# One activation table set for exp and ln, and the last key chunk in fp32 behind its query projection

## The chip, the cores and the metric

The kernel runs on all eight cores of one Trainium2 chip. Each core computes one of the eight images on its own, without traffic between cores; all run the same program. The metric is the device time of the slowest core, in microseconds (us).

## What is computed

Cut to what matters, for one image x of 256 channels and 128*128 positions (N = 16384):

```
x = x + L0(gn(x));  x = x + L1(gn(x))        # gn: mean and variance over groups of 8 channels
L0: q, k, v = split(qkv_w @ x)               # 4 heads of 32, 128 rows each
    q = softmax(q, over the 32 of a head) * 32**-0.5;  k = softmax(k, over all N);  v = v / N
    context = k @ v.T per head;  y = conv_w @ (context.T @ q) + conv_b
    y = (y - mean(y)) * rsqrt(var(y) + eps) * gamma + beta       # over all N
L1: hid = silu(mean over N of x @ w_se1.T);  w_b = w_conv + (hid @ w_se_out.T) reshaped
    out = w_b @ x
```

## The kernel before

A core keeps its image in SBUF as x_sb, in NCH = 32 chunks of 512 positions and two channel halves (h). fp32 values are multiplied as a rounded high part and a low part (type fp32r), three products for one (PARTS); the high part is a copy on ACT, the low part a subtraction on POOL or DVE.

**First statistics.** While the image arrives, DVE and ACT sum it up. TensorE (`group` matmuls, L641 to L651) averages over groups. DVE adds epsilon (L932), POOL raises to the power -0.5 into RR (L383), ACT and DVE fold RR into the query and key weights `wqk` (L498, L937). The `warm` matmuls (L638) multiply the identity into a bank that nobody reads, between these waits.

**Key loop.** For each chunk g TensorE projects keys and queries (L661), transposes the exponentials of the keys (`transpose_k`), the queries (`transpose_q`) and the normalised queries back (`transpose_back`, L699), multiplies the keys' exponentials with the image in token layout (`product_S`, L709 to L711, high and low parts) and adds up the query Gram matrix (L718). DVE: running maximum of the keys (`maximum_k`, L950), shift of the queries by their maximum (`shift_q`, L962 and L967), sums (`sums_q`, L973 and L977), low part of the exponentials (`low_e`, L988) and `accumulate` (L983), which rescales `acc` by `alpha` and adds the product. ACT: the exponentials, the high parts and the copies out of PSUM. POOL: `low_tokens` (L388), scaling of the queries (L396), their low part (L401). SP loads tokens and spills the transposed queries to `q_dram`. Each engine runs its instructions in the order in which they are written; semaphores (`wait_ge`) tie them together. The steps of a chunk are spread over three rounds of the loop, and the loop has one round more (NCH + 1) for the rest of the last chunk.

**End of the loop.** `acc` is transposed (L758) and scaled to sT, multiplied by the value weights (L768, `ctx`), normalised with the sum of the exponentials (column C of `acc`) and the value bias (`vbias`, L752, copied at L572), masked to heads (L1017), multiplied by the output weights (L774, MT). The mean and the variance of y come from MT and the Gram matrix (L794 to L801), POOL raises to the power again (L422) and multiplies by gamma into A (L423), in the middle of its low part of pair 1.

**First mixing.** 16 pairs of chunks; the queries come back from `q_dram`, ACT (even pairs from 4 on, and pairs 0 to 2) or POOL (odd ones) makes the high part (`mix_high`, L576 and L407), POOL the low part (`mix_low`, L417), TensorE multiplies (L784), DVE adds to x_sb (L1050), ACT squares (L596) with a sum for the second statistics.

**Second statistics and second mixing.** TensorE averages the sums (L813 to L826), DVE adds epsilon (L1067), POOL raises to the power (L450) and multiplies (L451), TensorE, ACT and DVE compute the hidden layer (L832, L620, L1071 to L1076), TensorE the image's weights (L840), and the second mixing (L862) runs over the 32 chunks and stores.

## Time and profile before

| | us |
|---|---|
| median of 3 runs | 431.21 (430.25 to 432.33) |
| the profiled execution | 432.02 |
| its span on the slowest core, 5 | 430.2 |
| its spans on cores 0 to 7 | 428.4, 429.4, 429.0, 429.8, 429.7, 430.2, 427.9, 429.5 |
| TensorE busy | 370.3 (86%) |
| DVE, ACT, POOL busy | 319.8, 274.7, 271.5 |

The span goes from the first to the last instruction of a core; the execution's own time has some 2 us around it. Busy time counts all stages together; where a stage begins and what it waits for has to be read in the time line.

### The profile page before, as it was taken

To read this page: it belongs to the slowest core of one execution; us is meant where nothing else is said; L and a number is where in the kernel's file an instruction comes from. 1 tells how busy PE (TensorE), PEld (TensorE's weight loads), DVE (VectorE), ACT (ScalarE), POOL (GpSimd) and SP (SyncE) were. 2 spreads that over 40 slices of the span, in tenths; PEclk is the share of its full clock that TensorE was granted. 3 is DMA by queue.
4 is the path that set the end of the run, shared out by engine and by line. 5 is a ranking of instruction groups with operands and counts; after the bars stand their busy time and mean duration, and the time that the engine had idled before them with its cause. 6 is when DMAs were issued, how large, how long until landed. Compare 5 with 4: busy or idle time off the path is not lost.

```text
span 430.2 us, 6158 instructions; the slowest of 8 cores (427.9 to 430.2 us)
## 1 busy us (share of the span) xinstructions
PE 370.3 (86%) x2068; PEld 320.8 (75%) x2068; DVE 319.8 (74%) x531; ACT 274.7 (64%) x482; POOL 271.5 (63%) x192
## 2 busy tenths in 40 slices
PE   0000089999999999999999999999999999999997
PEld 0000077799988999889998897788887888888886
DVE  3678664988888888888888875888854667676664
ACT  1200625999999999999999985798962434444331
POOL 2400011998888988998888988999944443343431
PEclk9999979999999999999999999888889888888888
DMA  7999966245444554344444467796820443434435
GB/s 213 320 341 338 333 194 141 78 146 145 127 120 124 148 144 110 139 123 148 146 116 132 123 164 227 204 292 160 208 67 20 188 184 146 189 155 167 176 146 197
DMA packets 24928, 73.57 MB, mean 171 GB/s; under 512 B 2624, under 2 KB 3008, under 8 KB 24640
## 3 DMA queue, kind: packets, MB, share of 16 engines
q1 hardware_dynamic: 24896, 73.17, 54.2%
q8 instruction: 17, 0.28, 0.3%
q14 instruction: 15, 0.12, 0.1%
HBM read 47.99 MB, written 26.21 MB: 172 GB/s over the span
## 4 chain that ended last, share of the span: by engine, by line
PE 81%; SPq 8%; DMA 4%; DVE 2%; POOL 2%; ACT 1%; issue 1%; DVEq 0%; ACTq 0%; POOLq 0%
PE PS L862 23%; PE PS L661 20%; PE PS L784 12%; SPq L252 8%; PE PS L679 6%; DMA x_sb<-x 4%; PE PS L709 3%; PE PS L718 3%; PE PS L710 3%; PE PS L711 3%; PE PS L699 3%; PE PS L638 1%; PE PS L840 1%; POOL qhl L401 1%; POOL xt_hl L388 1%
## 5 line engine op out<-in xcount | busy, mean ns | idle before, releaser
L661 PE MATMUL PS<-xhl,wqk 128*128 128x512 f32 x384 | 105.8, 412 | 0.0
L862 PE MATMUL PS<-xhl,e_hl 128*128 128x512 f32 (+1 forms) x378 | 97.1, 426 | 0.0
L862 PEld LDWEIGHTS PS<-xhl,e_hl 128*128 128x128 f32 x378 | 80.7, 216 | 16.2
L458 POOL TENSOR_TENSOR xhl<-x_sb,xhl 128x512 fp32r<-128x512 f32 x32 | 41.1, 1287 | 59.2 <-ACT xhl L616 57.3
L661 PEld LDWEIGHTS PS<-xhl,wqk 128*128 128x128 f32 x384 | 68.3, 191 | 11.6
L388 POOL TENSOR_TENSOR xt_hl<-xt,xt_hl 128x1024 fp32r<-128x1024 f32 x32 | 70.5, 2203 | 8.8 <-ACT xt_hl L525 8.8
L616 ACT ACTIVATE xhl<-x_sb 128x512 fp32r<-128x512 f32 x62 | 39.0, 631 | 56.8 <-PE PS L862 56.8
L396 POOL TENSOR_TENSOR work<-work,bn 128x512 f32<-128x512 f32 x32 | 58.4, 1825 | 22.1 <-DVE bn L977 22.1
L1096 DVE SCALAR_TENSOR_TENSOR x_sb<-PS,sm,x_sb 128x512 f32<-128x512 f32 (+1 forms) x65 | 48.0, 743 | 31.1 <-PE PS L862 30.0
L1050 DVE SCALAR_TENSOR_TENSOR x_sb<-PS,sm,x_sb 128x1024 f32<-128x1024 f32 x32 | 41.1, 1284 | 9.7 <-PE PS L784 9.5
L641 PE MATMUL PS<-sm,group 128*128 128x2 f32 x2 | 0.6, 348 | 52.7 <-DVE sm L908 52.7
L899 DVE BATCH_NORM_STATS2 bn<-x_sb 128x6 f32<-128x512 f32 x56 | 35.1, 682 | 14.4 <-DMA x_sb<-x 14.2
L525 ACT ACTIVATE xt_hl<-xt 128x1024 fp32r<-128x1024 f32 x32 | 33.9, 1061 | 13.9 <-PE PS L711 13.8
L401 POOL TENSOR_TENSOR qhl<-work,qhl 128x512 fp32r<-128x512 f32 x32 | 41.4, 1295 | 0.7 <-ACT qhl L541 0.7
L641 PEld LDWEIGHTS PS<-sm,group 128*128 128x128 f32 x2 | 0.5, 310 | 52.7 <-issue 52.7
L596 ACT ACTIVATE wide<-x_sb,sm 128x1024 bf16<-128x1024 f32 x32 | 36.3, 1137 | 4.8 <-DVE x_sb L1050 4.7
L882 DVE TENSOR_TENSOR xhl<-x_sb,xhl 128x1024 fp32r<-128x1024 f32 x30 | 35.4, 1179 | 3.0 <-ACT xhl L478 3.0
L709 PE MATMUL PS<-xt_hl,e_hl 128*128 128x258 f32 x128 | 36.4, 284 | 0.3 <-DVE e_hl L988 0.2
L710 PE MATMUL PS<-xt_hl,e_hl 128*128 128x256 f32 x128 | 36.1, 282 | 0.0
L711 PE MATMUL PS<-xt_hl,e_hl 128*128 128x258 f32 x128 | 35.9, 280 | 0.0
L679 PE MATMUL PS<-ident,work 128*128 128x128 f32 x256 | 33.2, 272 | 0.6 <-DVE work L967 0.6
L478 ACT ACTIVATE xhl<-x_sb 128x1024 fp32r<-128x1024 f32 x32 | 33.3, 1042 | 0.0
(199 smaller groups left out, 730.9 us busy)
## 6 DMA issues: line engine op xcount, KB each, us to landing
xt<-x_tok SPq DMA_DIRECT2D x32, 512.0 KB, 4.6
x<-x_sb SPq DMA_DIRECT2D x31, 512.0 KB, 2.6
x_sb<-x SPq DMA_DIRECT2D x12, 1024.0 KB, 21.7
q_dram<-work SPq DMA_DIRECT2D x32, 256.0 KB, 2.6
work<-q_dram SPq DMA_DIRECT2D x9, 512.0 KB, 4.8
x_sb<-x SPq DMA_DIRECT2D x7, 512.0 KB, 19.9
xt<-q_dram SPq DMA_DIRECT2D x7, 512.0 KB, 4.6
work<-se_w SPq DMA_DIRECT2D x4, 512.0 KB, 7.5
```

The costliest lines, as they stand in the source:

```text
L388: gp.tensor_tensor(xt_hl[:, :, S1C:S1C + C], xt_v[:, g % 2, :, :], xt_hl[:, :, 0:C].bitcast(F32), ALU.subtract).then_inc(xtl_ready, 1)
L396: gp.tensor_tensor(q4, q4, qinv[:, u, :].rearrange("p (t e) -> p t e", e=HEADS)[:, :, :, None] .to_broadcast([P, NT, HEADS, DH]), ALU.mult ...
L401: gp.tensor_tensor(qhl_tok[:, u, :, 1, :], q_tok[:, u, :, :], qhl_tok[:, u, :, 0, :].bitcast(F32), ALU.subtract).then_inc(ql_ready, 1)
L458: gp.tensor_tensor(xhl[:, b, 1, h, :], x_sb[:, n, h, :], xhl[:, b, 0, h, :].bitcast(F32), ALU.subtract).then_inc(x1l_pool, 1)
L661: last = mm(dst, wqk[:, a, h, w * HID:(w + 1) * HID], xhl[:, g % 2, b, h, :], start=(n == 0), stop=(n == len(PARTS) * NH - 1))
L679: last = transpose(dst[:, t * P:(t + 1) * P], src[:, t * P:(t + 1) * P], ident[:, :])
L709: mm(ps_S, e_hl[:, t, 0, :], high, start=(t == 0), stop=False)
L710: mm(ps_S[:, 0:C], e_hl[:, t, 0, :], low, start=False, stop=False)
L711: last = mm(ps_S, e_hl[:, t, 1, :], high, start=False, stop=(t == NT - 1))
L784: last = mm(mix_ring[n % 2 * NH + h][:, c, :], MThl[:, a, h * P:(h + 1) * P], q_pairs[n][:, c, b, :], start=(m == 0), stop=(m == len(PARTS ...
L862: last = mm(final(n, o, cols), WS[:, a, h, o * P:(o + 1) * P], parts[:, b, h, cols], start=(h == 0 and m == 0), stop=(h == NH - 1 and m == ...
L1096: v_.scalar_tensor_tensor(x_sb[:, n, o, cols], final(n, o, cols), DD[:, o:o + 1], x_sb[:, n, o, cols], ALU.add, ALU.add).then_inc(ring_use ...
```

## The change

The kernel writes the load of one activation table set (number 6) itself, at the start of ACT's program, and computes the three powers -0.5 as exp(-0.5 ln(x)) on ACT, with the epsilon as a bias (`eps`) or already in. The `powers` tile and POOL's three power instructions go, and DVE's two instructions that added epsilon; the products with gamma (A) and with DEV1 (DV) move from POOL to DVE.

The last chunk (31) leaves the loop. Its query projection and the copy of it stand in front of its key projection. The exponentials of its keys, after their transpose, are copied whole to `e_tok` in fp32 and multiplied with the tokens as they are, in fp32 (four matmuls); the same is done for its part of the Gram matrix (four fp32 matmuls). So chunk 31 has no high and low parts of tokens, of the keys' exponentials and of the queries. The sum of its exponentials comes from the activation itself (`k_sum`); ACT adds the rescaled column of `acc` to it, writes it on a diagonal (`z_diag`), and TensorE adds the value bias times that diagonal into the context, so that DVE needs one instruction for the context. The value bias itself is computed in round 0 of the loop.

After it: `copy_qT` of chunk 31 stands behind MT, `mix_high(1)` behind the high part of MT, the variance ahead of the mean on TensorE. The low part of pair 1 is one instruction. The last addition of the first mixing and its square are cut in two chunks. Fillers (`warm`): 3 more behind the last chunk's first half and 4 for 3 behind the means, 3 for 6 behind the variance, none at the loop's end, and 4 of 8 fewer in the second statistics. `high_mixed(1)` stands behind the hidden exponential. On SP, the loads of pairs 2 and 3 wait for the last product.

Cut to its core:

```
+LN_EXP_SET = 6
...
+        e_tok = e_k[:, NCH % 2, :].rearrange("p (t c) -> p t c", t=NT)
...
+        z_diag = gram[:, HID:2 * HID]
...
-            sp.wait_ge(xtl_ready, NCH)
+            sp.wait_ge(S_ps, NCH)
             load_queries(2)
+            load_queries(3)
             spill(NCH - 2)
-            sp.wait_ge(eT_ps, NCH)
-            load_queries(3)
-            sp.wait_ge(ql_ready, NCH)
+            sp.wait_ge(gram_ps, NCH)
             sp.wait_ge(qT_ps, NCH)
             load_queries(4)
...
-            pool.wait_ge(xgvar_ready, 1)
-            gp.tensor_tensor(RR, S1, powers[:, :], ALU.pow).then_inc(xdev_ready, 1)
...
+            for g in range(NCH - 2):
+                scale_q(g)
+                low_tokens(g + 1)
+                low_q(g)
+            scale_q(NCH - 2)
+            low_q(NCH - 2)
+            scale_q(NCH - 1)
...
-                for c in ((0, 1), (1, 2)) if n == 1 else ((0, 2),):
-                    gp.tensor_tensor(q_pairs[n][:, c[0]:c[1], 1, :], q_raw[n][:, c[0]:c[1], :],
-                                     q_pairs[n][:, c[0]:c[1], 0, :].bitcast(F32), ALU.subtract).then_inc(mixl_ready, 1)
-                    if n == 1 and c[0] == 0:
-                        pool.wait_ge(vec_in, 16)
-                        pool.wait_ge(yvar_ready, 1)
-                        step(gp.tensor_tensor(RS, VB, powers[:, :], ALU.pow))
-                        gp.tensor_tensor(A, RS, vecs[:, 1, :], ALU.mult).then_inc(a_ready, 1)
+                gp.tensor_tensor(q_pairs[n][:, :, 1, :], q_raw[n],
+                                 q_pairs[n][:, :, 0, :].bitcast(F32), ALU.subtract).then_inc(mixl_ready, 1)
...
-            pool.wait_ge(gvar1_ready, 1)
-            step(gp.tensor_tensor(R1, S1, powers[:, :], ALU.pow))
-            gp.tensor_tensor(DV, DEV1, R1, ALU.mult).then_inc(dev1_ready, 1)
...
+            sc.add_instruction(mybir.InstLoadActFuncSet(name=nc.get_next_instruction_name(), act_func_set_id=LN_EXP_SET,
+                                                        ins=[], outs=[]))
...
+            act.wait_ge(xgvar_ps, 1)
+            sc.activation(S1, ps_gvar, ACT.Ln, scale=1.0 / (MORE + 1.0), bias=eps[:, 0:1]).then_inc(xlog_ready, 1)
+            act.wait_ge(xlog_ready, 1)
+            sc.activation(RR, S1, ACT.Exp, scale=-0.5).then_inc(xdev_ready, 1)
...
-                sc.activation(e_k[:, u, :], ps_k[u], ACT.Exp, bias=shifts[:, (g + 1) % 3, 0:1]).then_inc(ek_ready, 1)
+                sc.activation(e_k[:, u, :], ps_k[u], ACT.Exp, bias=shifts[:, (g + 1) % 3, 0:1],
+                              accum_out=k_sum[:, :] if g == NCH - 1 else None).then_inc(ek_ready, 1)
...
+                    act.wait_ge(vbias_ps, 1)
+                    sc.activation(vbias[:, :], ps_vbias, ACT.Copy).then_inc(vbias_ready, 1)
...
-            act.wait_ge(vbias_ps, 1)
-            sc.activation(vbias[:, :], ps_vbias, ACT.Copy).then_inc(vbias_ready, 1)
+            copy_eT(NCH - 2)
+            high_q(NCH - 3)
+            exp_q(NCH - 2)
+            copy_qc(NCH - 1)
+            exp_k(NCH - 1)
+            act.wait_ge(eT_ps, NCH)
+            sc.activation(e_tok, ps_eT.rearrange("p (t c) -> p t c", t=NT), ACT.Copy).then_inc(etok_ready, 1)
+            rescale(NCH - 1)
+            copy_qT(NCH - 3)
+            high_q(NCH - 2)
+            exp_q(NCH - 1)
+            last_alpha = alpha[:, (NCH - 1) % 2:(NCH - 1) % 2 + 1]
+            act.wait_ge(acc_done, NCH - 1)
+            act.wait_ge(alpha_ready, NCH)
+            sc.activation(k_sum[:, :], acc[:, C:C + 1], ACT.Identity, scale=last_alpha, bias=k_sum[:, 0:1]).then_inc(ksum_ready, 1)
+            act.wait_ge(ksum_ready, 1)
+            sc.activation(z_diag, ident[:, :], ACT.Copy, scale=k_sum[:, 0:1]).then_inc(zdiag_ready, 1)
...
-            high_q(NCH - 1)
...
-            copy_qT(NCH - 1)
-            mix_high(1)
+            copy_qT(NCH - 2)
...
+            copy_qT(NCH - 1)
             sc.activation(MThl[:, 0, :], ps_mt, ACT.Copy).then_inc(mth_ready, 1)
+            mix_high(1)
+            act.wait_ge(yvar_ready, 1)
+            sc.activation(RS, VB, ACT.Ln).then_inc(ylog_ready, 1)
+            act.wait_ge(ylog_ready, 1)
+            sc.activation(RS, RS, ACT.Exp, scale=-0.5).then_inc(ypow_ready, 1)
...
+            act.wait_ge(sq_done, NH * (PAIRS - 1))
+            for c, col in enumerate((sq_cols[PAIRS - 1][:, 1:2], sq_half)):
+                act.wait_ge(ring_used, NH * PAIRS + c)
+                sc.activation(scratch[1][:, c, :], x_sb[:, NCH - 2 + c, 1, :], ACT.Square,
+                              scale=float(N) ** -0.5, bias=NB[:, 1:2], accum_out=col).then_inc(sq_done, 1)
+            act.wait_ge(gvar1_ps, 1)
+            sc.activation(S1, ps_gvar1, ACT.Ln, bias=eps[:, 0:1]).then_inc(log1_ready, 1)
+            act.wait_ge(log1_ready, 1)
+            sc.activation(R1, S1, ACT.Exp, scale=-0.5).then_inc(r1_ready, 1)
+            act.wait_ge(r1_ready, 1)
...
-            high_mixed(1)
             act.wait_ge(hidden_ps, 1)
             sc.activation(hid[:, 0:1], ps_hid, ACT.Exp, scale=-1.0).then_inc(hidden_exp, 1)
+            high_mixed(1)
...
             warm(9)
+            pe.wait_ge(x_last[0], 16)
+            warm(3)
             pe.wait_ge(xstat_ready, 1)
             mm(ps_gmean, group[:, :], mv[:, 1, :, 0], start=False, stop=True).then_inc(xmean_ps, 1)
-            warm(3)
+            warm(4)
...
-            warm(6)
...
+            warm(3)
...
+            transpose_k(NCH - 2)
+            pe.wait_ge(xl_ready, NCH)
+            product_q(NCH - 1)
+            product_k(NCH - 1)
+            transpose_back(NCH - 3)
+            transpose_q(NCH - 1)
+            gram_matrix(NCH - 3)
+            product_S(NCH - 2)
             transpose_k(NCH - 1)
+            pe.wait_ge(etok_ready, 1)
+            pe.wait_ge(xt_in[(NCH - 1) % 2], 16 * (NCH // 2))
+            pe.wait_ge(acc_done, NCH - 1)
+            for t in range(NT):
+                ins = mm(ps_S[:, 0:C], e_tok[:, t, :], xt_v[:, (NCH - 1) % 2, t, :], start=(t == 0), stop=(t == NT - 1))
+            ins.then_inc(S_ps, 1)
             transpose_back(NCH - 2)
-            warm(6)
-            pe.wait_ge(spread_ready, 1)
-            for h in range(NH):
-                ins = mm(ps_vbias, spread[:, h, :], wT[:, h, 2 * HID:3 * HID], start=(h == 0), stop=(h == NH - 1))
-            ins.then_inc(vbias_ps, 1)
-            product_S(NCH - 1)
-            gram_matrix(NCH - 2)
+            pe.wait_ge(q_shift, NCH)
             pe.wait_ge(acc_done, NCH)
             for h in range(NH):
                 ins = transpose(ps_sT[h], acc[:, h * P:(h + 1) * P], ident[:, :])
             ins.then_inc(sT_ps, 1)
-            transpose_back(NCH - 1)
+            gram_matrix(NCH - 2)
             pe.wait_ge(vbias_ready, 1)
-            warm(1)
+            pe.wait_ge(zdiag_ready, 1)
+            mm(ps_ctx, z_diag, vbias[:, :], start=True, stop=False)
             pe.wait_ge(sT_act, 1)
             pe.wait_ge(sT_dve, 1)
             for h in range(NH):
-                ins = mm(ps_ctx, sT[:, h, :], wT[:, h, 2 * HID:3 * HID], start=(h == 0), stop=(h == NH - 1))
+                ins = mm(ps_ctx, sT[:, h, :], wT[:, h, 2 * HID:3 * HID], start=False, stop=(h == NH - 1))
             ins.then_inc(ctx_ps, 1)
-            gram_matrix(NCH - 1)
-            warm(1)
+            pe.wait_ge(qn_ready, NCH)
+            for t in range(NT):
+                last_q = q_tok[:, (NCH - 1) % 2, t, :]
+                ins = mm(ps_gram[:, 0:HID], last_q, last_q, start=False, stop=(t == NT - 1))
+            ins.then_inc(gram_ps, 1)
             pe.wait_ge(wc_in, 16)
             pe.wait_ge(ctxm_ready, 1)
             mm(ps_mt, ctxm[:, :], convT[:, :], start=True, stop=True).then_inc(mt_ps, 1)
+            transpose_back(NCH - 1)
...
-            warm(3, ring[3])
             pe.wait_ge(sqs_ready, 1)
             mm(ps_gvar1, group[:, :], SQS, start=False, stop=False)
+            warm(1, ring[3])
             for n in range(PAIRS - 2, PAIRS):
                 pe.wait_ge(sq_done, NH * (n + 1))
-                ins = mm(ps_gvar1, group[:, :], sq_cols[n], start=False, stop=(n == PAIRS - 1))
-            ins.then_inc(gvar1_ps, 1)
-            warm(5, ring[3])
+                mm(ps_gvar1, group[:, :], sq_cols[n], start=False, stop=False)
+            pe.wait_ge(sq_done, MIXED)
+            mm(ps_gvar1[:, 1:2], group[:, :], sq_half, start=False, stop=True).then_inc(gvar1_ps, 1)
+            warm(3, ring[3])
...
-            dve.wait_ge(xgvar_ps, 1)
-            v_.tensor_scalar(S1, ps_gvar, 1.0 / (MORE + 1.0), EPS, ALU.mult, ALU.add).then_inc(xgvar_ready, 1)
+            dve.wait_ge(xdev_ready, 1)
...
+            low_e(NCH - 2)
+            maximum_k(NCH - 1)
+            sums_q(NCH - 2)
...
+            v_.tensor_reduce(qm4, q4, axis=AXX, op=ALU.max)
...
+            v_.tensor_tensor(q_sb[:, (NCH - 1) % 2, :, :].rearrange("p (t e) d -> p t e d", e=HEADS), q4,
+                             qm4[:, :, :, None].to_broadcast([P, NT, HEADS, DH]), ALU.subtract).then_inc(q_shift, 1)
+            accumulate(NCH - 2)
+            sums_q(NCH - 1)
+            dve.wait_ge(S_ps, NCH)
+            dve.wait_ge(alpha_ready, NCH)
+            last_alpha = alpha[:, (NCH - 1) % 2:(NCH - 1) % 2 + 1]
+            v_.scalar_tensor_tensor(acc[:, 0:C], acc[:, 0:C], last_alpha, ps_S[:, 0:C], ALU.mult, ALU.add).then_inc(acc_done, 1)
+            dve.wait_ge(ksum_ready, 1)
+            v_.reciprocal(sinv[:, :], k_sum[:, :])
             dve.wait_ge(sT_ps, 1)
             v_.tensor_scalar(sT[:, 1, :], ps_sT[1], RR[:, 1:2], None, ALU.mult).then_inc(sT_dve, 1)
-            dve.wait_ge(vbias_ready, 1)
+            dve.drain()
             dve.wait_ge(ctx_ps, 1)
-            v_.scalar_tensor_tensor(ps_ctxm, ps_ctx, sinv[:, 0:1], vbias[:, :], ALU.mult, ALU.add)
-            dve.drain()
-            v_.tensor_tensor(ctxm[:, :], ps_ctxm, headmask[:, :], ALU.mult).then_inc(ctxm_ready, 1)
+            v_.scalar_tensor_tensor(ctxm[:, :], ps_ctx, sinv[:, 0:1], headmask[:, :], ALU.mult, ALU.mult).then_inc(ctxm_ready, 1)
...
+            dve.wait_ge(ypow_ready, 1)
+            v_.tensor_tensor(A, RS, vecs[:, 1, :], ALU.mult).then_inc(a_ready, 1)
...
+            n = PAIRS - 1
+            for h, c in ((0, slice(0, 2)), (1, slice(0, 1)), (1, slice(1, 2))):
...
+            dve.wait_ge(r1_ready, 1)
+            v_.tensor_tensor(DV, DEV1, R1, ALU.mult).then_inc(dev1_ready, 1)
```

TensorE's order in the first statistics, up to the projections of chunks 0 and 1 (first matmul: fillers). Before:

```order
L638 MATMUL PS<-ident 128x128 x9
L645 MATMUL PS<-mv,group 128x2
L638 MATMUL PS<-ident 128x128 x3
L649 MATMUL PS<-sm,group 128x2 x2
L638 MATMUL PS<-ident 128x128 x6
L661 MATMUL PS<-xhl,wqk 128x512 x6
L732 MATMUL PS<-sm,wide 128x1 x2
L661 MATMUL PS<-xhl,wqk 128x512 x12
```

and now:

```order
L682 MATMUL PS<-ident 128x128 x12
L691 MATMUL PS<-mv,group 128x2
L682 MATMUL PS<-ident 128x128 x4
L695 MATMUL PS<-sm,group 128x2 x2
L682 MATMUL PS<-ident 128x128 x3
L707 MATMUL PS<-xhl,wqk 128x512 x6
L780 MATMUL PS<-sm,wide 128x1 x2
L707 MATMUL PS<-xhl,wqk 128x512 x6
L791 MATMUL PS<-wide,bn 128x128 x2
L707 MATMUL PS<-xhl,wqk 128x512 x6
```

The fillers are 12, 4 and 3 instead of 9, 3 and 6, and the value bias (L791) stands between the projections.

ACT's order at the end of the key loop, before from the copy of chunk 31's transposed exponentials (L519), now from the exponential of chunk 30's queries (L544) on. Before:

```order
L519 ACTIVATE e_hl<-PS 128x4x128
L541 ACTIVATE qhl<-work 128x4x128
L535 ACTIVATE work<-work 128x512
L547 ACTIVATE work,bn<-PS 128x512
L572 ACTIVATE vbias<-PS 128x128
L576 ACTIVATE xhl<-xt 128x2x512
L541 ACTIVATE qhl<-work 128x4x128
L583 ACTIVATE wide<-PS,sm 128x128
L547 ACTIVATE work,bn<-PS 128x512
L576 ACTIVATE xt_hl<-work 128x2x512
L588 ACTIVATE MT<-PS 128x256
L589 ACTIVATE wqk<-PS 128x256
```

and now:

```order
L544 ACTIVATE work<-work 128x512
L540 ACTIVATE work<-PS,qbias 128x512
L514 ACTIVATE work,k_sum<-PS,shifts 128x512
L589 ACTIVATE work<-PS 128x512
L521 ACTIVATE alpha<-shifts 128x1
L556 ACTIVATE work,bn<-PS 128x512
L550 ACTIVATE qhl<-work 128x4x128
L544 ACTIVATE work<-work 128x512
L597 ACTIVATE k_sum<-acc,k_sum,alpha 128x1
L599 ACTIVATE gram<-ident,k_sum 128x128
L603 ACTIVATE xhl<-xt 128x2x512
L608 ACTIVATE wide<-PS,sm 128x128
```

The query copy (L540) stands ahead of the key exponential (L514); the fp32 copy (L589), the rescaling, copy_qT(29) and high_q(30) stand between it and the last exponential of the queries (L544).

DVE's order at the same place, before from the accumulate of chunk 30 on, now from the low part of chunk 30's exponentials, up to the reciprocal of the key sums. Before:

```order
L983 SCALAR_TENSOR_TENSOR acc<-acc,alpha,PS 128x258
L962 TENSOR_REDUCE qm<-PS 128x16
L967 TENSOR_TENSOR work<-PS,qm 128x512
L988 TENSOR_TENSOR e_hl<-PS,e_hl 128x4x128
L973 TENSOR_REDUCE qsum<-work 128x16
L977 RECIPROCAL bn<-qsum 128x16
L983 SCALAR_TENSOR_TENSOR acc<-acc,alpha,PS 128x258
L1010 RECIPROCAL sinv<-acc 128x1
```

and now:

```order
L1055 TENSOR_TENSOR e_hl<-PS,e_hl 128x4x128
L1017 TENSOR_REDUCE shifts<-PS 128x1
L1021 TENSOR_REDUCE shifts<-shifts 128x1
L1040 TENSOR_REDUCE qsum<-work 128x16
L1044 RECIPROCAL bn<-qsum 128x16
L1082 TENSOR_REDUCE qm<-PS 128x16
L1086 TENSOR_TENSOR work<-PS,qm 128x512
L1050 SCALAR_TENSOR_TENSOR acc<-acc,alpha,PS 128x258
L1040 TENSOR_REDUCE qsum<-work 128x16
L1044 RECIPROCAL bn<-qsum 128x16
L1093 SCALAR_TENSOR_TENSOR acc<-acc,alpha,PS 128x256
L1095 RECIPROCAL sinv<-k_sum 128x1
```

The low part of chunk 31's exponentials is gone, and both accumulates stand behind the sums.

TensorE's order in the second statistics, from the copies of w_conv to the hidden layer. Before:

```order
L818 MATMUL PS<-w1T,ident 128x256 x2
L820 MATMUL PS<-sm,group 128x2
L638 MATMUL PS<-ident 128x128 x3
L823 MATMUL PS<-sm,group 128x2
L826 MATMUL PS<-convT,group 128x2 x2
L638 MATMUL PS<-ident 128x128 x5
L832 MATMUL PS<-sm,gram 128x1 x2
```

and now:

```order
L885 MATMUL PS<-w1T,ident 128x256 x2
L887 MATMUL PS<-sm,group 128x2
L889 MATMUL PS<-sm,group 128x2
L682 MATMUL PS<-ident 128x128
L893 MATMUL PS<-convT,group 128x2 x2
L895 MATMUL PS<-convT,group 128x1
L682 MATMUL PS<-ident 128x128 x3
L900 MATMUL PS<-sm,gram 128x1 x2
```

Two fillers fewer stand ahead of the square sums and two fewer behind them, and a matmul of one column (L895) is new.

## Rows read from the trace of the kernel before

**Rows 1.** The page: clock in 40 slices, chain by engine, one kind of load.
```profile
PEclk9999979999999999999999999888889888888888
...
PE 81%; SPq 8%; DMA 4%; DVE 2%; POOL 2%; ACT 1%; issue 1%; DVEq 0%; ACTq 0%; POOLq 0%
...
xt<-q_dram SPq DMA_DIRECT2D x7, 512.0 KB, 4.6
```
**Rows 2.** Time line, core 5, joint 1: start us, us, engine, line, operation [idle before].
```profile
58.62 0.38 PE L645 MATMUL PS<-mv,group 128*128 128x2 f32 x2 [1.80 <-DVE mv L915]
...
60.92 0.16 DVE L932 TENSOR_SCALAR sm<-PS 128x2 f32<-128x2 f32 x1 [0.72 <-PE PS L649]
...
61.92 1.28 ACT L498 ACTIVATE wqk<-wide,sm 128x128 fp32r<-128x128 f32 x4 [9.42 <-POOL sm L383]
...
63.30 2.91 PE L661 MATMUL PS<-xhl,wqk 128*128 128x512 f32 x6
...
66.25 0.69 DVE L950 TENSOR_REDUCE shifts<-PS 128x1 f32<-128x512 f32 x1 [2.14 <-PE PS L661]
```
**Rows 3.** Time line, core 1, the same place.
```profile
59.10 0.38 PE L645 MATMUL PS<-mv,group 128*128 128x2 f32 x2 [1.26 <-DVE mv L915]
...
61.13 0.16 DVE L932 TENSOR_SCALAR sm<-PS 128x2 f32<-128x2 f32 x1 [0.46 <-PE PS L649]
...
65.45 0.69 DVE L950 TENSOR_REDUCE shifts<-PS 128x1 f32<-128x512 f32 x1 [1.12 <-PE PS L661]
```
**Rows 4.** Time line, core 0, the same place.
```profile
61.29 0.16 DVE L932 TENSOR_SCALAR sm<-PS 128x2 f32<-128x2 f32 x1 [0.31 <-PE PS L649]
...
64.51 0.69 DVE L950 TENSOR_REDUCE shifts<-PS 128x1 f32<-128x512 f32 x1
```
**Rows 5.** Core 5, 60 to 66 us: busy PE, PEld, DVE, ACT, POOL, granted clock, DMA.
```profile
60.00:66.00 6.00, 6.00 (x22) 5.43 (x23) 2.02 (x10) 2.23 (x5) 2.50 (x2) 0.50 1.00 255
```
**Rows 6.** Time line, core 5, end of the key loop to mixing.
```profile
249.84 1.64 PE L661 MATMUL PS<-xhl,wqk 128*128 128x512 f32 x6
...
256.11 0.60 ACT L519 ACTIVATE e_hl<-PS 128x512 fp32r<-128x512 f32 x1 [0.22 <-PE PS L679]
...
257.90 0.69 DVE L973 TENSOR_REDUCE qsum<-work 128x16 f32<-128x512 f32 x1
...
258.34 0.27 ACT L572 ACTIVATE vbias<-PS 128x128 f32<-128x128 f32 x1
...
258.66 0.25 DVE L977 RECIPROCAL bn<-qsum 128x16 f32<-128x16 f32 x1
...
259.96 0.48 DVE L983 SCALAR_TENSOR_TENSOR acc<-acc,alpha,PS 128x258 f32<-128x258 f32 x1 [1.04 <-PE PS L711]
...
263.27 0.60 PE L774 MATMUL PS<-convT,ctxm 128*128 128x256 f32 x2
...
266.10 3.05 PE L784 MATMUL PS<-xhl,wqk 128*128 128x512 f32 x12
...
268.94 2.40 POOL L417 TENSOR_TENSOR qhl<-xt,qhl 128x1024 fp32r<-128x1024 f32 x1
```
**Rows 7.** Time line, core 5, second statistics.
```profile
318.22 1.06 PE L638 MATMUL PS<-ident 128*128 128x128 f32 x6
318.54 0.19 ACT L596 ACTIVATION_READ_ACCUMULATOR wide<-x_sb,sm 128x1 f32 x1
...
319.26 0.59 PE L826 MATMUL PS<-convT,group 128*128 128x2 f32 x4
...
320.12 0.72 POOL L450 TENSOR_TENSOR sm<-sm,powers 128x2 f32<-128x2 f32 x1 [3.81 <-DVE sm L1067]
...
321.26 0.47 PE L832 MATMUL PS<-sm,gram 128*128 128x1 f32 x3 [0.20 <-POOL sm L451]
```
**Rows 8.** ACT's groups up to 76 us (the table load), and its small exponential.
```profile
L471 ACT ACT_TABLE_LOAD x1 | 1.3, 1283 | 4.2 <-POOLq L361 4.2
...
321.88 0.17 ACT L620 ACTIVATE convT<-PS 128x1 f32<-128x1 f32 x1 [2.12 <-PE PS L832]
```

121 lines of the change are left out of this document (68 added, 53 removed).

## The prediction

> **What bounds the kernel now.** I read the page's chain and clock row first, then the time line of the three joints that the change touches: before the key loop, at its end, and between the two mixing stages. In the chain TensorE holds 81% of the span [rows 1], so what counts is when TensorE starts a stage and how long it waits between stages. The key loop runs at a granted clock near 1.0, most of the mixing stages at 0.8 (page, in tenths) [rows 1]; the change shortens neither of them inside, so I price only the joints.
>
> *Joint 1, first statistics to first projection.* On core 5, the slowest, DVE scales the group variance at 60.92, ACT starts the scaled weights at 61.92 and the first key maximum starts at 66.25: 5.33 us from the first [rows 2]. The same stretch takes 4.32 us on core 1 and 3.22 us on core 0 [rows 3, 4]. The work is identical; on core 5 the granted clock is 0.50 through it, that is 1.2 GHz [rows 5], and the six matmuls of the projection last 2.91 us [rows 2]. Ahead of that TensorE had stood idle 1.80 us before its matmul on the means on core 5 and 1.26 us on core 1 [rows 2, 3]. So the slowest core loses up to 5.33-3.22=2.11 us here to the clock.
>
> *Joint 2, end of the key loop to mixing.* TensorE starts the last key projection at 249.84 and the first mixing matmul at 266.10. POOL is nearly full behind it: its low part for pair 2 starts at 268.94, and the pairs after that queue up there [rows 6].
>
> *Joint 3, second statistics.* The last square sum is read by 318.54+0.19=318.73, but TensorE's fillers run from 318.22 for 1.06 us, so the last sums start only at 319.26 and end at 319.85. DVE's added epsilon, POOL's power (0.72) and a product follow, and the hidden layer starts at 321.26 [rows 7].
>
> **Part by part, against the profiled run of 432.02 us (span 430.2). The median of the runs is 431.21, 0.8 lower, and the same difference is taken from it.**
>
> *Powers by Ln and Exp on ACT.* Joint 1: from DVE's start to ACT's weights is 1.00 us, of which DVE 0.16 [rows 2] and POOL's power about 0.72, the same form as in [rows 7]. ACT's small Exp takes 0.17 [rows 8]; two of them and two hand-overs of 0.07 or so give about 0.5. The Ln also reads a bias column, so I count a gain of 0.45, between 0.2 (each step twice as long) and 0.55. Joint 3: 319.85 to 321.26 is 1.41. Out go DVE's add with its hand-over (0.27, from 319.85 to the power at 320.12) and the power (0.72); in come 0.34 and a hand-over of 0.1: 0.86, gain 0.55. Joint 2: the power there becomes two ACT steps; it feeds DVE's first additions, and DVE catches up on TensorE in that stage, so nothing by itself. But ACT's copy mix_high(2) is now queued behind them, see below.
>
> The order has one ACT_TABLE_LOAD, as before, and one costs 1.283 us [rows 8]. The Trainium skill (ScalarE: Activation LUTs, What ACT_TABLE_LOAD costs) puts a switch to another set at about 2.66 us with its drain; the trace agrees on the load, and no run here shows the drain. By it six switches would be about 16 us, an estimate; by the rows' one load the sum has none.
>
> *Fillers at joint 1.* Three more stand behind the wait for x_last[0], four instead of three follow the means, three instead of six the variance. Three fillers are six records; at the 1.06 us that six take in [rows 7] they leave about 0.7 of core 5's 1.80 us of idle, less than core 1's 1.26. I therefore give core 5 core 1's pace, 4.32, less the 0.45 of the powers: 3.87 instead of 5.33, gain 1.45 with the powers included. Bounds: core 0's pace (3.22-0.45, gain 2.55), or a clock as low as before with two more slow records ahead of the variance (gain 0.3).
>
> The Trainium skill (TensorE: Matmul & The Clock Gate, Part 1) says that the number of matmuls at the low level differs between runs of one kernel. The three cores agree with it; it speaks for a wide range here, not for another sum.
>
> *Value bias moved to the front.* Its two matmuls stand between the first query projection and the second key projection, and its copy (0.27 [rows 6]) stands on ACT in front of the copy high(2), on which the start of the loop hangs. Cost 0.27, bounds 0 and 0.6 (the matmuls too). At the loop's end it leaves a place where TensorE waited anyway: nothing.
>
> *The last chunk.* Both projections of chunk 31 now run back to back, queries first. Twelve such matmuls take 3.05 [rows 6], so the keys are there at 249.84+3.05=252.9. Then DVE goes through its new order: key maximum (0.69, and about 0.15 for the small one behind it), sums of query chunk 30 (0.69, reciprocal 0.25), maximum and shift of query chunk 31 (0.69 each), accumulate (0.48), with about 0.1 at four hand-overs: 256.7. On ACT the copies and exponentials of 0.6 us each that stand from transpose_k(31) on (eT at 256.1 at the earliest, rescale, copy_qT(29) with its 0.19 read, high_q(30), exp_q(31)) end near 258.6. TensorE's fp32 product, four matmuls of 256 columns, starts at about 256.8. One such takes 0.60 alone [rows 6]; four take 1.7 (overlapped) to 2.4, so it ends between 258.5 and 259.2. DVE does the sums of query 31 before the last accumulate, since they stand first in its queue: 258.65, +0.69+0.08+0.25, then 0.45 for the accumulate: 260.1. Before, it ended at 259.96+0.48=260.44 [rows 6]. So what the fp32 product saves (a POOL and a DVE low part) is mostly spent in DVE's and ACT's queues: gain 0.35. Behind it one DVE step on the context less: the output weights matmul, before at 263.27 [rows 6], starts some 0.6 earlier. The first mixing matmul however waits for copy_qT(31), now behind MT on ACT, then for the mean and the low half of MT on DVE: about 265.7 against 266.10. POOL: the low part of pair 1 needs mix_high(1), on ACT behind the high half of MT: 265.75 to 268.15 (2.40 each [rows 6]); mix_high(2), behind Ln and Exp, ends near 268.4, so the low part of pair 2 starts at 268.45 instead of 268.94. TensorE's start says 0.4, POOL's 0.5; I take 0.5. Bounds: 0.5 lost if ACT's queue is longer than I add up, and 3.4 gained if only TensorE's own work, some 13 us from 249.84, counted. I stay near the first, as every step of it has a row of this place.
>
> *SP's queue.* The loads of pairs 2 and 3 go when the fp32 product has read the tokens (258.7); the spills of chunks 30 and 31 go 1 to 3 us later than before. Pair 2's load takes 4.6 us [rows 1] and is copied at 267.4. Hidden, with 4 us to spare.
>
> *Joint 3, the rest.* Four of six filler records between the sums go (4/6 of the 1.06 less the last one's way through the array, 0.6 us) and one small matmul for the half square comes (0.15): gain 0.45. The split of the last add and square only moves 318.73, for which TensorE doesn't wait: nothing. high_mixed(1) moves behind the hidden Exp, and has the time of the expert weights' matmuls: nothing.
>
> **Sum.** -1.45 +0.27 -0.5 -0.55 -0.45 = -2.7 us: 429.3 for the profiled run, 428.5 for the median.
>
> **Rivals.** *A, the clock stays up at joint 1 on all cores*, as on core 0: 1.1 more, 427.4. *A', it falls there as before*, since idle remains and core 1 fell too: 1.15 less, 429.6.
>
> *B, the clock falls at joint 2.* All of the old fillers there go, and waits open, about 0.9 us before the fp32 product and 1.2 us before the transposes of acc, like the idle that preceded the fall on cores 1 and 5 [rows 2, 3]. Core 5's low stretch was at least 6 us [rows 5]; 6 us of TensorE's work at half pace cost 3.0: 431.5, slower than before. It decides from 2.7 us, that is 5.4 us of low clock on the slowest core. Against it: TensorE is busy before and between these waits.
>
> *C, joint 2 opens more than I add up*, because DVE's and ACT's hand-overs are shorter: 1.5 instead of 0.5, 427.5. *D, the change doesn't keep to one table*: six loads of 1.283, 436.2; the order speaks against it.
>
> **How the numbers follow.** Forecast 0.50 (428.5, own range 427.6 to 429.4), A 0.14, A' 0.13, B 0.12, C 0.10, D 0.01. The range 426.9 to 431.4 takes in A, A', C and the lower part of B. Half a per cent, 2.2 us, is about what a measurement of this kernel can tell from no change: below 429.05 are A, C, four fifths of the forecast and a bit of A': 0.68. Above 433.4 are D and B with other terms missed too: 0.06. Within: 0.26.
>
> **What would show it.** Core 5's stretch from the variance to the first key maximum about 3.9 us after the variance is out (A 2.8, A' 5.0), with the clock beside it. ACT's Ln and Exp at about 0.2 each, one table load. From the pair of last projections to the first mixing matmul 15.9 us, acc ready 10.3 us after that pair starts, DVE waiting there for exp_q(31). The granted clock 1.00 up to mixing (B: 0.50 within it). From the last square sums to the hidden layer 0.86. The prediction is wrong if mixing starts over 1 us off, if its pairs wait for POOL, or if the clock in the mixing stages differs from before.

## The result, and the profile after

| | before | changed |
|---|---|---|
| median of 9 runs each, one chip | 430.25 (427.89 to 432.33) | 434.23 (430.28 to 437.81) |
| profiled execution | 432.02 | 434.17 |
| its span on the slowest core | 430.2 (core 5) | 432.4 (core 7) |

The ratio is 1.0095, 95% interval 1.0054 to 1.0137: the changed kernel is slower by about 1%, where 0.6% faster was forecast, and 434.23 lies outside the range. In some executions, whatever the kernel, the cores of one die show a lower granted clock and the time is some per cent longer: ratios and intervals are of the executions without this, and of the fourth chip below, where it was nearly always so, there are medians alone.

Core 7, the slowest one after, tells where the time went. The table gives when each stage starts in the two profiled executions (us from the span's start):

| core 7 | before | after | after minus before |
|---|---|---|---|
| first key maximum (DVE) | 66.72 | 63.90 | -2.82 |
| first mixing matmul | 266.44 | 270.07 | +3.63 |
| last means of the second statistics | 316.31 | 320.79 | +4.48 |
| hidden layer | 321.43 | 324.88 | +3.45 |
| expert weights | 323.18 | 327.07 | +3.89 |
| second mixing | 326.77 | 331.6 | +4.8 |
| end | 429.5 | 432.4 | +2.9 |

The first joint gives 2.8 us, where 1.45 was forecast for the slowest core. Then 6.45 us are lost between the first key maximum and the first mixing matmul, and 0.85 in the first mixing. The statistics give one back up to the hidden layer and lose 1.4 from there to the second mixing. The second mixing gives about two: its granted clock from 332 to 430 is 0.87 on core 7, 0.84 before. It is shorter on all eight cores (98.5 to 100.9 us against 102.7 to 103.7); why the chip granted more there is not shown.

The page of the changed kernel: TensorE's granted clock in 40 slices, the chain that ended last, and the DMA issues of the first queries:

```profile
PEclk9999999999999999999999996988888888889889
...
PE 79%; SPq 7%; DMA 6%; POOL 2%; DVE 2%; ACT 2%; issue 2%; DVEq 0%; ACTq 0%; POOLq 0%
...
xt<-q_dram SPq DMA_DIRECT2D x7, 512.0 KB, 4.3
```

Against [rows 1] the clock row has a 6 in slice 25, at 259 to 270 us. TensorE's share of the chain is 79% instead of 81%, and a line `DMA xt<-q_dram` has come into it. The chain of core 7, at the end of the key loop, says what that is (start, us, what):

```profile
255.39 0.33 SPq L272
...
255.83 6.22 DMA xt<-q_dram
...
262.07 0.03 ACT xhl L603
...
263.04 0.36 ACT wide L608
```

For 6.22 us the chain is one load; TensorE itself stands still for 3.94 us in the time line below. It is `load_queries(0)`, the first pair of chunks of the mixing.

**Joint 2 after.** Core 5, time line (start, us, engine, line, operation, tiles, count, idle before and what ended it):

```profile
255.27 0.59 ACT L556 ACTIVATE work<-PS 128x512 f32<-128x512 f32 x1
...
255.97 0.33 SPq L272 DMA_DIRECT2D q_dram<-work  x1
...
256.41 0.38 SPq L277 DMA_DIRECT2D xt<-q_dram  x1
...
258.50 0.41 PE L822 MATMUL PS<-ident,acc 128*128 128x128 f32 x2 [0.83 <-DVE acc L1093]
...
262.18 1.06 ACT L603 ACTIVATE xhl<-xt 128x1024 fp32r<-128x1024 f32 x1 [4.49 <-DMA xt<-q_dram]
263.14 0.35 ACT L608 ACTIVATE wide<-PS,sm 128x128 f32<-128x128 f32 x1
...
263.55 1.23 PE L831 MATMUL PS<-wide 128*128 128x128 f32 x4 [3.94 <-ACT wide L608]
...
266.27 1.06 PE L840 MATMUL PS<-convT,ctxm 128*128 128x256 f32 x2
...
270.70 1.65 PE L851 MATMUL PS<-xhl,wqk 128*128 128x512 f32 x6
```

The same things in the kernel before, on ACT and on SP:

```profile
251.95 0.60 ACT L547 ACTIVATE work<-PS 128x512 f32<-128x512 f32 x1
...
258.51 1.05 ACT L576 ACTIVATE xhl<-xt 128x1024 fp32r<-128x1024 f32 x1
```

```profile
252.66 0.33 SPq L267 DMA_DIRECT2D q_dram<-work  x1
253.10 0.38 SPq L272 DMA_DIRECT2D xt<-q_dram  x1
255.67 0.37 SPq L272 DMA_DIRECT2D work<-q_dram  x1
```

Read it backwards. The scaling of sT on ACT (L608) waits for nothing but its place: `mix_high(0)` (L603) stands ahead of it, and that waits for the load. The load stands on SP behind the spill of chunk 29 (L272), and the spill waits for `copy_qT(29)` (L556), which the change put behind the fp32 copy of the last chunk's exponentials (L589) and the rescaling, at 255.27 instead of 251.95. The whole program starts 1.77 us earlier on this core (first key maximum 64.48 against 66.25 [rows 2]), so the load is issued 5.1 us later within the key loop than before. It then takes until 262.18. The old kernel had the copy of pair 0 at 258.51, behind other work on ACT and with no wait for the load. But the margin was small: by the trace the load had landed 0.88 us before the copy on this core, and 0.3 to 1.6 us before it on the others.

**The clock behind it.** Windows of core 5 after (us, busy us of PE, PEld, DVE, ACT, POOL, granted clock, DMA share, GB/s):

```profile
250.00:258.00 8.00, 6.98 (x46) 5.98 (x44) 4.47 (x11) 4.74 (x12) 4.18 (x4) 1.00 0.08 31
258.00:264.00 6.00, 1.56 (x10) 1.40 (x11) 0.78 (x4) 1.82 (x4) 1.73 (x2) 0.86 0.83 243
264.00:270.00 6.00, 5.41 (x22) 4.22 (x21) 1.55 (x7) 2.24 (x6) 1.67 (x1) 0.57 0.50 178
```

While TensorE stands still the clock falls, and what follows runs at 0.57, near its lower level, 1.2 GHz: two small matmuls of the output weights last 1.06 us (266.27) against 0.60 in the runs below where it stayed up. This is rival B, but it follows from the wait; it is not the waits that I had seen.

### The profile page after: what moved, and what is told of

Its sections match the earlier page's. It is cut to its first block, busy times and chain, and to the rows that moved or that the text cites. A ratio compares the mean times of both kernels' runs of the same rounds, so it can differ in the third digit from the quotient of the medians.

```text
span 432.4 us, 6115 instructions; the slowest of 8 cores (425.6 to 432.4 us)
## 1 busy us (share of the span) xinstructions
PE 366.3 (85%) x2046; PEld 315.8 (73%) x2046; DVE 319.0 (74%) x530; ACT 275.3 (64%) x491; POOL 266.2 (62%) x184
## 4 chain that ended last, share of the span: by engine, by line
PE 79%; SPq 7%; DMA 6%; POOL 2%; DVE 2%; ACT 2%; issue 2%; DVEq 0%; ACTq 0%; POOLq 0%
PE PS L930 22%; PE PS L707 20%; PE PS L851 9%; SPq L257 7%; PE PS L725 6%; DMA x_sb<-x 5%; PE PS L757 3%; PE PS L758 3%; PE PS L759 3%; PE PS L766 3%; PE PS L745 3%; PE PS L682 2%; DMA xt<-q_dram 1%; PE PS L908 1%; POOL xhl L425 1%
## 5 line engine op out<-in xcount | busy, mean ns | idle before, releaser
L707 PE MATMUL PS<-xhl,wqk 128*128 128x512 f32 x384 | 104.7, 408 | 0.3 <-ACT wqk L506 0.3
L930 PE MATMUL PS<-xhl,e_hl 128*128 128x512 f32 (+1 forms) x378 | 94.0, 416 | 0.0
L930 PEld LDWEIGHTS PS<-xhl,e_hl 128*128 128x128 f32 x378 | 78.1, 209 | 15.7
L389 POOL TENSOR_TENSOR xt_hl<-xt,xt_hl 128x1024 fp32r<-128x1024 f32 x31 | 68.4, 2207 | 14.4 <-ACT xt_hl L534 14.4
L1135 DVE SCALAR_TENSOR_TENSOR x_sb<-PS,sm,x_sb 128x1024 f32<-128x1024 f32 x30 | 38.2, 1283 | 7.5 <-PE PS L851 7.0
L401 POOL TENSOR_TENSOR qhl<-work,qhl 128x512 fp32r<-128x512 f32 x31 | 40.1, 1294 | 2.2 <-ACT qhl L550 2.2
L534 ACT ACTIVATE xt_hl<-xt 128x1024 fp32r<-128x1024 f32 x31 | 32.9, 1063 | 13.4 <-PE PS L759 13.2
L950 DVE TENSOR_TENSOR xhl<-x_sb,xhl 128x1024 fp32r<-128x1024 f32 x30 | 35.4, 1180 | 3.0 <-ACT xhl L482 3.0
L627 ACT ACTIVATE wide<-x_sb,sm 128x1024 bf16<-128x1024 f32 x31 | 35.2, 1137 | 1.5 <-DVE x_sb L1135 1.0
L757 PE MATMUL PS<-xt_hl,e_hl 128*128 128x258 f32 x124 | 35.2, 284 | 0.2 <-issue 0.2
L758 PE MATMUL PS<-xt_hl,e_hl 128*128 128x256 f32 x124 | 35.0, 282 | 0.0
L759 PE MATMUL PS<-xt_hl,e_hl 128*128 128x258 f32 x124 | 34.8, 280 | 0.0
```

Source lines behind the costliest of these rows:

```text
L389: gp.tensor_tensor(xt_hl[:, :, S1C:S1C + C], xt_v[:, g % 2, :, :], xt_hl[:, :, 0:C].bitcast(F32), ALU.subtract).then_inc(xtl_ready, 1)
L401: gp.tensor_tensor(qhl_tok[:, g % 2, :, 1, :], q_tok[:, g % 2, :, :], qhl_tok[:, g % 2, :, 0, :].bitcast(F32), ALU.subtract).then_inc(ql_r ...
L707: last = mm(dst, wqk[:, a, h, w * HID:(w + 1) * HID], xhl[:, g % 2, b, h, :], start=(n == 0), stop=(n == len(PARTS) * NH - 1))
L757: mm(ps_S, e_hl[:, t, 0, :], high, start=(t == 0), stop=False)
L758: mm(ps_S[:, 0:C], e_hl[:, t, 0, :], low, start=False, stop=False)
L759: last = mm(ps_S, e_hl[:, t, 1, :], high, start=False, stop=(t == NT - 1))
```

## The experiments

The timed runs of before had medians of 417.0 us on the second and fifth chip, 417.35 on the third and 432.1 on the fourth. The second, third and fifth grant a clock near 1.0 in the mixing stages, where the first grants 0.81, so I compare within a chip. "First key maximum to mixing" below is always from the loop's first key maximum on DVE (L1017 after, L950 before) to the first mixing matmul, over the 8 cores of a profiled execution; before it is 199.7 to 199.9 on all cores, after 203.5 to 206.3.

**1. ACT's order.** The scaling goes ahead of the copy of pair 0:

```diff
-            mix_high(0)
             act.wait_ge(sT_ps, 1)
             sc.activation(sT[:, 0, :], ps_sT[0], ACT.Copy, scale=RR[:, 0:1]).then_inc(sT_act, 1)
+            mix_high(0)
```

> The changed kernel with one swap on ACT: the scaling of sT (L608) stands ahead of mix_high(0). Theory 1: in the changed kernel copy_qT(29) moved behind the fp32 copy, so SP's spill of chunk 29, and the load of pair 0 behind it, start at 256 instead of 253; the load lands at 262, and ACT sits on mix_high(0) with the scaling of sT, for which TensorE waits, queued behind. Then here TensorE is free at about 259: the product ctx starts 4 us earlier than in the changed kernel (259.5 against 263.5 on core 5), but the high part of pair 0 still waits for the load until 262, its low part until 264.6, so mixing starts at about 265 instead of 270.7, and the time falls by 4 to 6 us. Theory 2 (rival B of the prediction): the clock falls of itself since fillers are gone and waits opened; then it is still near 0.7 between 258 and 270, mixing starts at 268 or later, and the time falls by less than 2 us.

Measured: 1.0045 [1.0029, 1.0062]; first key maximum to mixing 200.0 to 202.9. The scaling came at + 194.5 on all cores, so the context went through at once. By the ratios this is some 2.8 us below the changed kernel (1.0111 and 1.0114 in run 7), less than the 4 to 6 of theory 1 and more than the 2 of theory 2. On core 7 the wait came up again two steps later:

```profile
261.89 1.06 ACT L603 ACTIVATE xhl<-xt 128x1024 fp32r<-128x1024 f32 x1 [3.36 <-DMA xt<-q_dram]
262.85 0.58 ACT L556 ACTIVATE work<-PS 128x512 f32<-128x512 f32 x1
```

```profile
263.67 0.63 PE L744 MATMUL PS<-ident,work 128*128 128x128 f32 x4 [2.99 <-ACT work L556]
```

A copy of queries stands on ACT behind `mix_high(0)`, and TensorE transposes it ahead of the next step. The wait of an engine's queue moves to whatever is next in it.

**2. The copy of chunk 29 early**, on ACT:

```diff
             exp_k(NCH - 1)
+            copy_qT(NCH - 3)
             act.wait_ge(eT_ps, NCH)
...
             rescale(NCH - 1)
-            copy_qT(NCH - 3)
```

> The changed kernel with copy_qT(29) back ahead of the fp32 copy on ACT, right behind the last key exponential. Theory 1: SP spills chunk 29 at about 253.7 and loads pair 0 at 254.1, it lands at about 259, mix_high(0) ends at 260.1, the scaling of sT follows at once: mixing starts at 266 to 267, the time falls by 4 to 5 us. Theory 2: as in the first run of this call, clock near 0.7 at 258 to 270 all the same, less than 2 us.

Measured: 1.0031 [1.0014, 1.0049]; 199.5 to 202.9, six of eight cores 199.5 to 200.3. The load is issued at 252.05 on core 5. By the ratios this is some 3.4 us below the changed kernel, where 4 to 5 were expected: the copy of pair 0 still starts when the load lands, on all eight cores, and on core 3, where it landed last, the scaling comes at + 196.1.

**3. SP's order alone.** The load of pair 0 goes ahead of the spill of chunk 29, of which it has no need:

```diff
-            for g in range(NCH - 1):
+            for g in range(NCH - 2):
...
             load_queries(0)
+            spill(NCH - 3)
```

> The changed kernel with SP's queue alone changed: the load of pair 0 stands ahead of the spill of chunk 29. ACT, DVE, POOL and TensorE keep their orders. Theory 1: the load starts at about 250.7 and lands by 256, mix_high(0) starts at 257.7 behind z_diag without a wait, sT is scaled at 259, mixing starts at 265 to 266, the granted clock stays 1.00 up to there; 5 to 6 us less than the changed kernel. This is the purest test, since only SP moves. Theory 2: no more than 2 us less.

Measured: 414.67 in the profiled execution, the only one that can be set beside the 417.0 of before; 199.8 to 199.9 on all eight cores. SP and ACT, core 5:

```profile
250.58 0.38 SPq L277 DMA_DIRECT2D xt<-q_dram  x1
```

```profile
257.47 1.04 ACT L604 ACTIVATE xhl<-xt 128x1024 fp32r<-128x1024 f32 x1
258.82 0.37 ACT L609 ACTIVATE wide<-PS,sm 128x128 f32<-128x128 f32 x1 [0.31 <-PE PS L823]
```

Nothing on ACT or TensorE was touched, and the whole loss of joint 2 is gone. The same kernel on the fourth chip:

> The changed kernel with only SP's order mended once more: the load of pair 0 ahead of the spill of chunk 29. The first time it had one undisturbed timed run (414.7) and so no ratio. Theory (the late load and what follows from it are the whole loss): 0.993 to 0.997 of the kernel before, mixing at first key maximum + 199.8 on all cores. Rival (something else in the changed kernel costs as much as the load, and the single run was luck): 0.999 or above.

Measured: 430.79 against 432.1, 0.997; 199.82 to 199.85 on all cores, as on the second chip. The total is a comparison of medians and has no interval; the start of the mixing is what repeats.

**4. The late load in the kernel before.** One wait is put in front of it:

```diff
             sp.wait_ge(xtl_ready, NCH - 1)
+            sp.wait_ge(eT_ps, NCH)
             load_queries(0)
```

> The kernel before with one wait more on SP: the load of pair 0 waits for the transposes of the last chunk's exponentials (255.9 instead of 253.1 on core 5). Here too mix_high(0) stands ahead of high_q(31) and the scaling of sT on ACT. Theory 1: the load lands near 261, ACT waits 2 to 3 us for it, TensorE's waits there open and its clock falls on some cores; mixing starts 3 to 5 us later, and the time rises by about as much, 0.7 to 1.1%. Theory 2 (the loss comes from the new orders and missing fillers): the old kernel has slack, and the time rises by less than 1 us.

Measured: 1.0067 [1.0043, 1.0092]; 200.0 to 202.7. Core 7, SP and then ACT:

```profile
257.28 0.38 SPq L272 DMA_DIRECT2D xt<-q_dram  x1
```

```profile
262.48 1.06 ACT L577 ACTIVATE xhl<-xt 128x1024 fp32r<-128x1024 f32 x1 [2.76 <-DMA xt<-q_dram]
```

One instruction issued late makes the old kernel slower, without any of the change. The load goes 3.0 us later here, against 5.1 in the changed kernel, and the time rises by 2.8 us, at the lower end of what was expected; mixing starts 0.3 to 3.0 us later, where 3 to 5 were expected. On core 7 the clock fell as well: 6.22 us from the scaling to mixing, 5.1 on the others. So a late load is by itself enough for a loss (run 4), and with the load in time the loss of joint 2 is gone (run 3).

**5. The parts by themselves, on before.** Ln and Exp instead of POOL's three powers, with one table set; the first of them:

```diff
-            gp.tensor_tensor(RR, S1, powers[:, :], ALU.pow).then_inc(xdev_ready, 1)
...
+            sc.activation(S1, ps_gvar, ACT.Ln, scale=1.0 / (MORE + 1.0), bias=eps[:, 0:1]).then_inc(xlog_ready, 1)
+            act.wait_ge(xlog_ready, 1)
+            sc.activation(RR, S1, ACT.Exp, scale=-0.5).then_inc(xdev_ready, 1)
```

> The kernel before with the powers on ACT alone: one table set, Ln and Exp at the three places, the products with gamma and DEV1 on DVE, and high_mixed(1) behind the hidden Exp; the last chunk, the fillers and the low part of pair 1 in two pieces stay. As in the prediction: 0.45 less at the first statistics and 0.55 less at the second, 0 at the first mixing: from TensorE's variance to the first key maximum 3.4 instead of 3.9 on a core whose clock holds; about 1.0 us less in all, 0.25%. Rival: TensorE's fillers cover less, so the clock falls on more cores and nothing is gained.

Measured: 416.28 and 417.15 against 417.35, too few executions for a ratio. Last means to hidden layer 4.75 instead of 5.1; the clock still fell at joint 1 on most cores (from the variance to the first maximum 3.5 us on one core, 4.6 to 6.4 on seven). The fillers of joint 1 alone:

```diff
             warm(9)
+            pe.wait_ge(x_last[0], 16)
+            warm(3)
             pe.wait_ge(xstat_ready, 1)
...
-            warm(3)
+            warm(4)
...
-            warm(6)
+            warm(3)
```

> The kernel before with the fillers of the first statistics as changed (three behind the last chunk's first half, 4 for 3, 3 for 6). Prediction's forecast: the clock holds longer, the slowest core gains 1.0 us; rival A: it holds on all cores, the stretch from the variance to the first key maximum is 3.9 us on every core instead of 3.9 to 6.4, and the slowest core gains 2 us. With the changed kernel's eight cores all at 3.4, I now expect A, and 1.5 to 2.5 us less.

Measured: 0.9949 [0.9934, 0.9965]; 3.86 to 3.88 on all cores, the granted clock 1.00 from 58 to 66. The changed kernel has 3.3 to 3.4. So 0.5 us of joint 1 is the powers', and the rest is the fillers'.

**6. The small product in PSUM.** Run 3 still needed 47.9 us from the first mixing matmul to the last means, where run 5 with the fillers alone has 46.8 at the same clock. The core 5 rows of the changed kernel, DVE and POOL:

```profile
271.35 1.27 DVE L1121 TENSOR_SCALAR sm<-sm 128x2 f32<-128x2 f32 x1
```

```profile
270.21 2.38 POOL L425 TENSOR_TENSOR xt_hl<-work,xt_hl 128x1024 fp32r<-128x1024 f32 x1 [4.54 <-ACT xt_hl L603]
```

Two numbers per partition take 1.27 us, and they end at 272.62, with POOL's subtraction (272.59). In the kernel before the same instruction takes 0.17 us. POOL has done the first half of its low part of pair 1 by then, and stands waiting for the variance, to raise it to the power. DVE and POOL, core 5 before:

```profile
265.95 0.17 DVE L1039 TENSOR_SCALAR sm<-sm 128x2 f32<-128x2 f32 x1
```

```profile
266.77 0.70 POOL L422 TENSOR_TENSOR sm<-sm,powers 128x2 f32<-128x2 f32 x1 [0.81 <-DVE sm L1043]
```

The cut in halves was not what kept the two apart. The first kernel of run 5 keeps it and takes the power away from POOL, and there the halves run through and DVE's instruction takes 1.27 to 1.29 us on all cores. Core 5 there, DVE and POOL:

```profile
265.25 1.29 DVE L1047 TENSOR_SCALAR sm<-sm 128x2 f32<-128x2 f32 x1
```

```profile
264.00 2.51 POOL L417 TENSOR_TENSOR xt_hl<-work,xt_hl 128x512 fp32r<-128x512 f32 x2
```

The first mixing is 47.0 us there, against 46.8 with the fillers alone, so the delay costs some 0.2 us in that order of the work, and 1.2 in the changed one, as the next run shows. The edit gives the instruction a PSUM operand, on top of run 3:

```diff
-            v_.tensor_tensor(D2, ps_ymean, DELTA, ALU.mult)
+            v_.tensor_tensor(ps_d2, ps_ymean, DELTA, ALU.mult)
             dve.drain()
-            v_.tensor_scalar(VAR1, D2, EPS, None, ALU.subtract)
+            v_.tensor_scalar(VAR1, ps_d2, EPS, None, ALU.subtract)
```

> The run with the load of pair 0 ahead of the spill, and one operand moved: D2, which DVE's subtraction for VAR1 reads, lies in PSUM instead of SBUF. In that run the subtraction takes 1.37 us instead of 0.17 and ends with POOL's low part of pair 1. Theory A: DVE's instruction, both of whose operands are in SBUF, waits for POOL's subtraction of 2.4 us; read from PSUM it takes 0.16, the variance is ready 1.2 us earlier, mix_high(2) and the low part of pair 2 start 1.2 us earlier, and mixing, where TensorE waits for POOL at this chip's full clock, is 0.5 to 1 us shorter. Theory B: it waits for something else of POOL's or of its own; then it stays at 1.3 us.

Measured: 0.9951 [0.9932, 0.9969] on the third chip. DVE and POOL, core 5:

```profile
264.15 0.16 DVE L1123 TENSOR_SCALAR sm<-PS 128x2 f32<-128x2 f32 x1
```

```profile
263.11 2.38 POOL L427 TENSOR_TENSOR xt_hl<-work,xt_hl 128x1024 fp32r<-128x1024 f32 x1 [2.44 <-ACT xt_hl L605]
266.24 2.41 POOL L427 TENSOR_TENSOR qhl<-xt,qhl 128x1024 fp32r<-128x1024 f32 x1 [0.75 <-ACT qhl L605]
```

It takes 0.16 us in the middle of POOL's 2.38, and first mixing matmul to last means is 46.7 to 46.8. In this run, however, the clock fell in the second statistics on five of eight cores. Core 1 there, and core 1 of run 3 on the second chip, windows as above:

```profile
312.00:318.00 6.00, 5.59 (x33) 4.99 (x31) 1.71 (x12) 3.36 (x11) 2.23 (x2) 0.71 0.02 6
```

```profile
312.00:318.00 6.00, 5.25 (x46) 4.27 (x49) 2.25 (x13) 3.90 (x11) 2.66 (x2) 1.00 0.17 57
```

From the hidden layer to the expert weights it is 2.73 on that core (1.82 in run 3), and 5.19 from there to the second mixing (3.59). The next run puts the old number of fillers there again:

```diff
-            warm(1, ring[3])
+            warm(3, ring[3])
...
-            warm(3, ring[3])
+            warm(5, ring[3])
```

> The load of pair 0 ahead, the small product on the correction's path kept in PSUM, and three and five fillers again between the last sums of the second statistics, as in the kernel before, instead of one and three. With one and three the granted clock fell there on 5 of 8 cores in the run with the operand in PSUM: up to 2.7 us from the hidden layer to the expert weights (1.8 elsewhere) and up to 5.2 from there to the second mixing (3.6 elsewhere). Theory 1 (the missing fillers let the clock fall): 1.8 and 3.6 on all cores, the stretch from the last means to the hidden layer some 0.4 longer than the 4.2 of the changed kernel, slowest core 1 to 2 us faster than with one and three fillers: 0.989 to 0.993 of the kernel before. Rival (the clock falls there for another reason, such as the gap of the wait for the second powers, which the fillers don't reach): up to 2.7 and 5.2 again, and 0.995 to 0.997.

Measured: 430.37 against 432.1, 0.996, where theory 1 had 0.989 to 0.993. The clock stays up: 1.74 and 3.60 on all cores. But last means to hidden layer is 4.8 to 5.1 instead of the 4.1 to 4.4 of run 3 on this chip. The fillers cost some 0.7 on every core, to save up to 2.5 on some. With ACT's next copy moved besides:

```diff
             mix_high(1)
+            mix_high(2)
             act.wait_ge(yvar_ready, 1)
...
-            mix_high(2)
             for n in range(PAIRS):
```

> As the last one, and ACT's copy mix_high(2) ahead of Ln and Exp, so that GpSimd's low part of pair 2 doesn't wait for the variance. With the operand in PSUM alone the low part of pair 2 starts 2.7 us behind the first mixing matmul, right behind that of pair 1. Theory 1 (GpSimd's chain of low parts is full there, so nothing is gained, and Ln and Exp come 0.5 us later, which DVE catches up): within 0.2% of the kernel without it, 46.7 us from the first mixing matmul to the last means. Rival (the start of pair 2's low part is still held by mix_high(2)): that stretch 46.3 or less, 0.3 to 0.5 us faster. Rival 2 (the powers 0.5 us later hold the ring of results): 47.0 or more.

Measured: 430.53, no different from the last (0.9964). POOL's low part of pair 2 does start right behind that of pair 1, but TensorE does not become faster by it.

**7. The wait or the clock?** The changed kernel again, on the third chip:

> The changed kernel as it is, on the chip of the experiments, where the kernel before takes 417 us at a granted clock near 1.0 in the mixing stages. Theory 1 (late load of pair 0, a stall of 4 us at the key loop's end, and a falling clock behind it): 3 to 5 us over the kernel before, and 5 to 7 us over the run with the load ahead of the spill. From the first key maximum to the first mixing matmul 203 us or more on every core, against 199.8. Theory 2 (the loss on the first chip came from its lower clock): within 1 us of the kernel before here.

Measured: 1.0114 [1.0091, 1.0137]; 203.5 to 208.5. Then the same kernel with fillers in the three waits of joint 2, first on the fourth chip:

```diff
+            warm(2)
             pe.wait_ge(etok_ready, 1)
...
+            warm(10)
             pe.wait_ge(sT_act, 1)
...
+            warm(2)
             pe.wait_ge(wc_in, 16)
```

> The changed kernel as it is (the load of pair 0 still behind the spill of chunk 29), with TensorE fillers in the three waits between the key loop and mixing: two ahead of the fp32 product, ten ahead of the wait for the scaled context rows (they hold the 3.9 us that it stands there), two ahead of the wait for the masked context. Measured so far from ACT's scaling of the context rows to the first mixing matmul: 5.1 us in the kernel before, 6.6 to 7.6 in the changed one with a granted clock of 0.57 to 0.86 there, 5.4 where the load was moved forward. Theory 1 (the late load costs 2.3 to 4.7 us, and a fallen clock 1.3 to 2.2 on top of it): the scaling itself stays as late (first key maximum + 196.8 to 199.5), but the 5.4 to 5.6 us behind it come back, so mixing starts at + 202.2 to 205 instead of 203.5 to 206.3 (208.5 in one case); the total ends some 1.5 us below the changed kernel, 1.005 to 1.009 of the kernel before. Rival (the clock falls whatever fillers stand there, since they end with the wait still open): the 6.6 to 7.6 us stay, 1.011. Rival 2 (the fillers themselves come late and push the context matmul): scaling to mixing over 5.7 at a clock of 1.0.

Measured: 435.95 against 432.1, 1.009, the scaling at + 197.0 to 200.1 and 5.73 to 5.77 from it to mixing. Without the changed kernel on the same chip this settles nothing on the total. The next three kernels ran on one chip, the fifth:

> The changed kernel as it is, beside the ones below on one chip: 1.009 to 1.012 of the kernel before by both theories (it was 1.0095 and 1.0114 on two chips), ACT's scaling at first key maximum + 196.7 to 201, 6.6 to 7.6 us from there to the first mixing matmul.

> The changed kernel with fillers in the three waits before mixing, beside the changed kernel on one chip. The first time it took 5.74 us on all cores from the scaling of the context rows to mixing, but there was no run of the changed kernel beside it, and its 435.95 stood to 432.1 as the changed kernel had stood on other chips (1.009). Theory 1 (the clock's share, 1 to 2 us of the joint, reaches the end): 1.0 to 2.0 us below the changed kernel, 1.005 to 1.009 of before. Rival (what the clock gives at joint 2 is lost again, in joint 3 or because the slowest core is one on which the load lands latest and the clock had fallen little): within 0.5 us of the changed kernel.

> The changed kernel with the load of pair 0 ahead of the spill of chunk 29 and the small product of the correction in PSUM, one and three fillers in the second statistics as in the changed kernel, beside the changed kernel. It repairs the two waits that the change opened and leaves the fillers. Theory: 0.993 to 0.997 of before, and 5 to 7 us below the changed kernel, of which 4.0 to 6.5 at joint 2 and 0.5 to 1.1 in the mixing stages. Rival (with joint 2 mended the clock falls in the second statistics often enough to take the gain): 0.998 or above.

| fifth chip | ratio to before | key maximum to ACT's scaling | scaling to mixing |
|---|---|---|---|
| before | 1 (417.01) | 194.6 to 194.8 (profile of the first chip) | 5.1 |
| changed | 1.0111 [1.0091, 1.0131] | 196.8 to 198.7 | 5.3 to 7.6 |
| changed, fillers at joint 2 | 1.0086 [1.0066, 1.0107] | 196.7 to 199.4 | 5.7 (one core 7.3) |
| load ahead, product in PSUM | 0.9935 [0.9915, 0.9956] | 194.5 (one core 195.2) | 5.4 |

Core 3, 264 to 270, of the changed kernel and of the one with fillers:

```profile
264.00:270.00 6.00, 5.40 (x25) 4.16 (x24) 1.79 (x9) 2.29 (x5) 1.46 (x2) 0.63 0.60 193
```

```profile
264.00:270.00 6.00, 5.41 (x28) 4.23 (x27) 4.08 (x11) 2.79 (x7) 2.54 (x2) 1.00 0.44 166
```

On core 3, and on seven cores of eight by the stretch to mixing, the fillers keep the clock up. On core 2, where the load landed last, they ended 2.42 us before the scaled rows were ready; TensorE stood idle again, and the clock from 264 to 270 is 0.77. In all they bring 0.25% of 417, about 1.0 us; the two intervals overlap, so this gain is not clear of noise. Mending the load and the operand brings 1.8%, 7.3 us, and there the intervals are far apart. Of these 7.3 the fallen clock at joint 2 has about one, and DVE's wait for POOL about one (47.9 against 46.7 in run 6). That leaves some 5 for the late load by subtraction. The trace shows the scaling 2.3 to 4.3 us late in this execution; the rest was not taken apart. The forecasts were 1.0 to 2.0 us for the fillers and 5 to 7 for the mended kernel.

## Why the prediction was wrong, by its own steps

**The step that failed is "SP's queue".** It looked at the loads of pairs 2 and 3, the spills of chunks 30 and 31 and pair 2's copy, and ended "Hidden, with 4 us to spare". The list of ACT's work in "The last chunk" even had `copy_qT(29)` in its new place, behind eT and the rescale. What I did not do was to follow it off ACT: the spill of chunk 29 waits for this copy, and the load of pair 0 stands behind the spill on SP. Nor did I price `mix_high(0)` as a wait: it was taken as a copy of 1 us in front of the scaling, as before. The load is 4.6 us [rows 1] and had come 0.3 to 1.6 us before its copy; issued 5.1 us later, it holds ACT, which holds the scaling, which holds TensorE. Of the two halves the load's place weighs more: with the scaling moved ahead (run 1) joint 2 is still up to 3 us longer than before, and with the load in time (run 3) the order on ACT costs nothing. Joint 2 stood in the sum with -0.5; measured is +3.7 to +6.5 from the first key maximum to mixing.

**The last chunk otherwise.** Shifted by core 5's earlier start of 1.77, the forecast had the fp32 product at 255.0 and the last accumulate finished at 258.3; they were at 255.24 and 258.35. The order of DVE and ACT was added up well, up to the place where the load came in. With the load mended, joint 2 gives 0.0, not 0.5: in run 3 the scaling comes 0.25 earlier and the output weights matmul 0.6, but from it to mixing it takes 3.45 instead of 2.83. DVE's steps for the variance and the mean stand ahead of the low half of MT, and on TensorE the matmuls of the mean, which wait for these steps, stand ahead of the mixing, which starts right behind them. Core 5 of the same kernel on the fourth chip, DVE and TensorE:

```profile
262.68 0.41 DVE L1116 TENSOR_TENSOR wqk<-PS,wqk 128x256 fp32r<-128x256 f32 x1
```

```profile
262.96 0.58 PE L869 MATMUL PS<-mu,MT 128*128 128x1 f32 x4
263.41 4.58 PE L852 MATMUL PS<-xhl,wqk 128*128 128x512 f32 x12
```

**Joint 1: mechanism right, size too small.** The fillers hold the clock on all cores, which was rival A. From the variance being out (61.72, where Ln starts) to the first maximum (64.48) core 5 takes 2.76 us; forecast 3.87, rival A 2.8. The gain of that stretch is 2.6 instead of 1.45, and the variance's own matmuls ahead of it give 0.4 more. The first maximum of core 5 is only 1.77 us earlier all the same, because its variance matmuls start at 61.08 instead of 59.87; over the cores they start between 59.4 and 61.1 after and 59.3 and 60.6 before, so most of this is spread between executions. Rows of core 5 after, TensorE and ACT, against [rows 2]:

```profile
61.08 0.61 PE L695 MATMUL PS<-sm,group 128*128 128x2 f32 x4
```

```profile
61.72 0.26 ACT L499 ACTIVATE sm<-PS,eps 128x2 f32<-128x2 f32 x1 [7.95 <-PE PS L695]
62.02 0.20 ACT L501 ACTIVATE sm<-sm 128x2 f32<-128x2 f32 x1
62.25 1.28 ACT L506 ACTIVATE wqk<-wide,sm 128x128 fp32r<-128x128 f32 x4
```

Ln starts to the weights 0.53, forecast 0.55 (1.00 less 0.45). Run 5 has the same parts apart: 3.87 from the variance's matmul with the fillers alone, 3.4 with both, so the powers are worth 0.47. The cover that I left as "core 1's pace" was enough for the full clock.

**Joint 3: sum right, terms off by a little, and its price missed.** Forecast -1.0, measured 5.1 to 5.4 before and 4.1 to 4.35 after. The powers gave 0.35 (run 5; forecast 0.55), and the fewer fillers 0.5 on the chips with the full clock (4.75 in run 5, 4.25 in run 3) and 0.7 on the fourth (run 6); forecast 0.45. Rows of core 5 after, against [rows 7]:

```profile
324.62 0.91 PE L682 MATMUL PS<-ident 128*128 128x128 f32 x6
324.79 0.26 ACT L645 ACTIVATE sm<-PS,eps 128x2 f32<-128x2 f32 x1 [0.65 <-PE PS L895]
325.09 0.20 ACT L647 ACTIVATE sm<-sm 128x2 f32<-128x2 f32 x1
```

What the forecast left at nothing is that these fillers also carried the clock through the expert weights. In the six profiled executions with the old number of them the hidden layer to the expert weights takes 1.74 or 1.75 us on all 48 cores; in the eleven with fewer it is over 2 us, up to 2.73, on 31 of 88. Core 7 of the changed kernel there:

```profile
324.00:330.00 6.00, 5.90 (x59) 4.08 (x62) 0.96 (x6) 1.68 (x5) 2.54 (x2) 0.72 0.00 0
```

**The power of the first mixing, "nothing by itself", was not nothing.** With the power gone from POOL, its low part of pair 1 and DVE's subtraction of two numbers ran into each other for 1.1 us, and mixing takes 47.9 instead of 46.8 at one clock; 46.7 with the operand in PSUM (run 6). The forecast had the low part at one piece of 2.40 and did not ask what ran beside it.

**Rival B** named the clock, and the idle TensorE of joint 2 as its reason, with 5.4 us at low clock as the point from which it decides. The clock fell as it said, but behind a wait of 3.94 us that B did not contain. Run 7 puts the fallen clock of the joint at about 1 us, and the traces of the first chip at 1.3 to 2.2 (6.65 to 7.56 from the scaling to mixing, 5.36 in run 3), not the 3.0 that B had. Its sign was right for a reason that it did not have, which is luck.

B's own waits slowed nothing ahead of the mixing: in the six profiled executions with the load in time the granted clock from 246 us to the first mixing matmul is 1.00 on all 48 cores, and the scaling to mixing takes 5.35 to 5.46 us. Right behind it B has a part. On 18 of these 48 cores the clock over the first 6 us of the mixing is 0.72; in the kernel before and its three variants (runs 4 and 5) it is 1.00 on all 32. Where the chip otherwise grants 1.00 the first mixing is at most 0.1 us longer on such cores. On the fourth chip, in the two kernels of run 6, it is 50.7 to 51.1 us on them and 49.2 to 49.8 on the others. What this has in the loss of the first chip was not measured apart.

**The tables (D)** behaved: one ACT_TABLE_LOAD. The value bias at the front was not taken apart by a run.

**What the sum would have been.** -2.7 us was forecast. The version with the load ahead and the product in PSUM measures -2.0 to -2.7 (0.9951 and 0.9935 of 417). That it comes near the forecast is luck: the fillers of joint 1 alone measure 0.9949, -2.1 (run 5), so the larger joint 1 pays for nearly all of it, joint 2 gives nothing, and what joint 3 and the powers give is partly lost to the clock behind them. What decided the sign was one load that nobody had moved by hand.

The profile points that the prediction asked for: core 5's joint 1 about 3.9 (2.76, which is A's, clock 1.00), Ln and Exp near 0.2 (0.26 and 0.20), one load of tables, acc 10.3 us after the last pair of projections starts (248.27 to 258.35, 10.08), first mixing 15.9 after it (22.4), clock 1.00 up to mixing (0.57), last sums to hidden layer 0.86 (from 324.75 to 325.63, 0.88). The fifth and sixth fail, and they are the loss.

## What to carry to other kernels

When a change moves an instruction back on one engine, follow its result through every queue until it reaches a transfer, and list what else stands behind that transfer in its queue: here a copy on ACT held a spill, the spill a load that had nothing to do with it, and the load, through a copy placed ahead of urgent work on an in-order engine, TensorE. A load whose data are ready belongs ahead of a store whose data are not, and a copy that waits for a load does not belong ahead of a short step on the critical path. Fillers ahead of a stage are worth the clock of that stage where they keep it up (2.1 us of 417 in run 5, for a few small matmuls), and taking them out elsewhere has to be charged with the clock of the stage behind. An instruction that leaves an engine also takes its wait with it: here POOL's wait for the variance had kept POOL out of DVE's way.

## What the hardware showed that was not expected

**A DVE instruction on 128x2 numbers waits for POOL.** `TENSOR_SCALAR sm<-sm` takes 1.27 and 1.37 us beside a POOL subtraction and ends within 0.03 us of it (272.62 and 272.59 on core 5 after); with its operand in PSUM 0.16 us, under the same kind of POOL instruction. The `TENSOR_TENSOR` of the same size just ahead of it, with one operand in PSUM, took 0.16 both times. The Trainium skill (SBUF — State Buffer, Who interferes with whom) says that `tensor_scalar` can enter a mode that needs the pair of ports shared with GpSimd, and that the one that comes second is blocked for the whole instruction, while one with at most one SBUF input outside these modes is not. The three measurements here agree with it.

**An idle stretch can cost more than its length, and not the same on every core.** The wait of 3.94 us on core 5 cost its length, and then 2.2 us more (1.3 at the least, over the cores), because the next 6 us ran at 0.57. On core 2 of the changed kernel on the fifth chip TensorE's wait was 2.04 us, the clock stayed at 1.00 until 264, and the stretch from the scaling to mixing took 5.29 us; on core 0 of the same execution, with a wait of 2.02 us, the clock was 0.65 and 0.50 from 260 to 264, and it took 6.81.

**Chips differ more than the change.** The kernel before takes 430.25 on the first chip and 417.0 on the second. The granted clock in mixing is 0.81 on the first and near 1.0 on the second. The sign and the size of the loss were the same on three chips (1.0095, 1.0114, 1.0111).
